# Attention and mixture-of-LoRA block on 8 cores: weights loaded group by group, the mean's product split and moved, second keys placed half by GpSimd

## What was changed

The loads of Wk and Wq for groups 1 to 3 become six transfers, one for each group, each followed by the x rows of the same number: wk1, wq1, x1, wk2, wq2, x2, wk3, wq3, x3. The x rows 0 go ahead of the mask of tile 0. The mask of tile 1 and `b` are issued only after the first DMAs of the keys. M for groups 1 to 3 becomes M for group 1 (128 columns) and M for groups 2 and 3 (256 columns); they stand behind the scores of unit 0 and of unit 1. The keys K of group 2 move up one unit. Half of the key pieces of group 1 (four of eight) are copied by POOL in unit 0 instead of by DMA. The keys of group 0 are taken piece by piece: DVE subtracts a pair of pieces as soon as ACT has copied it, and the first pair of scores waits for the first four low pieces only. DVE's bias from the mask moves behind the halves of the first queries. Many entries of the tables move by a unit. The products of `mean_of` by itself write another bank and keep their numbers; the new lists `WARM_IN`, `HALVES_FIRST`, `EXPS_FIRST`, `STAGES_FIRST` are empty, and the new branches `wq` and `ar` on POOL are not used by the tables.

```diff
-BEFORE = [("M", 0), ("K", 0), ("Q", 0, 0, WHOLE), ("M", 1)]
+BEFORE = [("M", 0), ("K", 0), ("Q", 0, 0, WHOLE)]
 PLAN = {
-    0: [("K", 1)],
-    1: [("K", 2)],
+    0: [("M", 1), ("K", 1), ("K", 2)],
+    1: [("M", 2)],
     2: [("Q", 0, 1, WHOLE)],
...
-    8: [("PV", 0, 0, 0)],
-    9: [("PV", 0, 0, 1)],
-    11: [("PV", 0, 1, WHOLE)],
-    12: [("Q", 1, 0, 0)],
+    9: [("PV", 0, 0, WHOLE)],
+    11: [("PV", 0, 1, 0)],
+    12: [("PV", 0, 1, 1)],
+    13: [("Q", 1, 0, 0)],
...
 PREPARE_LO = {
     0: [("centre", 1), ("stats", 0, 1), ("wq", 1), ("stats", 0, 2)],
-    1: [("centre", 2)],
-    2: [("stats", 0, 3)],
-    3: [("centre", 3), ("wq", 2)],
+    1: [("centre", 2), ("stats", 0, 3), ("wq", 2)],
+    2: [("centre", 3)],
...
 POOL = {
-    2: [("wv", 0), ("wv", 1)],
-    3: [("wv", 2), ("wv", 3)],
+    0: [("key1",)],
+    1: [("wv", 0), ("wv", 1)],
+    2: [("wv", 2)],
+    3: [("wv", 3)],
...
+                sp.dma_start(xrow0[:, 0, :], x_rows[0, :, 0, :]).then_inc(x0_loaded[0], 16)
                 sp.dma_start(mask_in[:, 0, :, :], mask_rows[0]).then_inc(loaded["mask0"], 16)
-                sp.dma_start(wq_raw[:, 1:G, LO, :, :], Wq[:, 1:G, :, :]).then_inc(loaded["wq123"], 16)
-                sp.dma_start(wk_raw[:, 1:G, LO, :, :], Wk[:, 1:G, :, :]).then_inc(loaded["wk123"], 16)
+                for g in range(1, G):
+                    sp.dma_start(wk_raw[:, g, LO, :, :], Wk[:, g, :, :]).then_inc(loaded[f"wk{g}"], 16)
+                    sp.dma_start(wq_raw[:, g, LO, :, :], Wq[:, g, :, :]).then_inc(loaded[f"wq{g}"], 16)
+                    sp.dma_start(xrow0[:, g, :], x_rows[0, :, g, :]).then_inc(x0_loaded[g], 16)
...
+                    for nth, (place, rows) in enumerate(key_blocks(g)):
+                        if g > 1 or nth >= HG:
+                            sp.dma_start(raw(place), raw(k_parts[rows, g % 2, :, :])).then_inc(keys_placed[g], 16)
+                    if g == 1:
+                        sp.dma_start(mask_in[:, 1, :, :], mask_rows[1]).then_inc(loaded["mask1"], 16)
+                        sp.dma_start(b_raw[:, :], Bb).then_inc(loaded["b"], 16)
...
-                            for place, rows in key_blocks(0):
+                            for nth, (place, rows) in enumerate(key_blocks(0)):
+                                dve.wait_ge(key0_hi, nth // 2 * 2 + 2)
                                 last = less(place[:, LO, :], psum[rows, 0:KEYS], place[:, HI, :])
+                                if nth == HG - 1:
+                                    last.then_inc(key0_lo, 1)
...
+                    elif what == "key1":
+
+                        pool.wait_ge(probs_normed, u + 1)
+                        pool.wait_ge(keys_zeroed, 1)
+                        pool.wait_ge(lo["K"], 2)
+                        for nth, (place, rows) in enumerate(key_blocks(1)):
+                            if nth < HG:
+                                nc.gpsimd.tensor_copy(place, raw(k_parts[rows, 1, :, :])).then_inc(keys_pooled, 1)
+                                pool.wait_ge(keys_pooled, nth + 1)
```

More of the change, by code:

```diff
@@ L539, in stage @@
                         pe.wait_ge(constants, 1)
-                        pe.wait_ge(loaded["wq0" if a[1] == 0 else "wq123"], 16)
-                        groups = slice(0, 1) if a[1] == 0 else slice(1, G)
+                        groups = MEANS[a[1]]
+                        for g in range(groups.start, groups.stop):
+                            pe.wait_ge(loaded[f"wq{g}"], 16)
                         cols = (groups.stop - groups.start) * P
```

193 lines of the change are left out of this document (113 added, 80 removed).

## The computation

```python
x = x + attention(layernorm(x), ctx, ctx, mask, Wq, Wk, Wv, Wo)
x = x + ffn(layernorm(x))

def attention(queries, keys, values, mask, Wq, Wk, Wv, Wo):   # 16 heads of 32
    q = einsum('bsd,hdk->bhsk', queries, Wq)
    k = einsum('bsd,hdk->bhsk', keys, Wk)                     # 154 keys
    v = einsum('bsd,hdk->bhsk', values, Wv)
    attn = einsum('bhsk,bhtk->bhst', q, k) / sqrt(32)
    attn = where(mask == 0, -inf, attn)
    o = einsum('bhst,bhtk->bhsk', softmax(attn), v)           # then heads side by side
    return einsum('bsd,ed->bse', o, Wo)

def mole(x, W, b, A, Bm, Rw):                                 # 3 experts of rank 8
    gates = softmax(einsum('bsd,de->bse', x, Rw))
    z = einsum('bsd,edr->ebsr', x, A) * gates
    return x @ W + b + einsum('ebsr,erh->bsh', z, Bm) / 8

def ffn(x): return mole(relu(mole(x, W1, b1, A1, B1, R1)), W2, b2, A2, B2, R2)
```

## The kernel as it stood

| core 4, us | busy | share of the span |
|---|---|---|
| PE | 352.1 | 95% |
| PEld | 285.5 | 77% |
| DVE | 182.6 | 49% |
| ACT | 158.0 | 43% |
| POOL | 97.7 | 26% |

### One profiled run, no edit

How to read it: one execution, slowest core, us unless ns; L and a number is a source line. 1 busy time by engine, 2 the same in 40 slices (tenths; PEclk the granted TensorE clock), 3 DMA queues, 4 the chain that set the end, 5 groups by cost and what they waited for, 6 DMA issues and landing times.

```text
span 370.8 us, 4885 instructions; the slowest of 8 cores (366.3 to 370.8 us)
## 1 busy us (share of the span) xinstructions
PE 352.1 (95%) x1674; PEld 285.5 (77%) x1674; DVE 182.6 (49%) x567; ACT 158.0 (43%) x457; POOL 97.7 (26%) x119
## 2 busy tenths in 40 slices
PE   7777899889999999999999999999999999999995
PEld 6656788768888887887878787877787778777774
DVE  3477799899898995334434432323531010101023
ACT  2636999998887895303313131311310010101020
POOL 9135787687555764001001000000000000000000
PEclk9988999999999999999999999999999999999999
DMA  7996215400003022009930000000030000000003
GB/s 120 256 306 164 62 26 198 146 0 2 1 3 115 1 76 97 0 2 276 342 119 0 0 3 0 0 0 2 0 115 0 0 2 0 0 0 2 0 0 113
DMA packets 12471, 23.59 MB, mean 64 GB/s; under 512 B 960, under 2 KB 3520, under 8 KB 11968
## 3 DMA queue, kind: packets, MB, share of 16 engines
q1 hardware_dynamic: 12448, 23.30, 21.1%
HBM read 20.25 MB, written 2.10 MB: 60 GB/s over the span
## 4 chain that ended last, share of the span: by engine, by line
PE 77%; DVE 9%; DMA 5%; SPq 4%; ACT 3%; issue 2%; DVEq 0%; ACTq 0%
PE bank L666 23%; PE bank L629 23%; PE bank L566 16%; PE bank L648 4%; DVE probs L1140 3%; DMA wq_raw<-Wq 3%; PE bank L480 3%; PE bank L637 2%; PE bank L490 2%; DMA xT_raw<-xT 2%; SPq L421 1%; ACT probs L881 1%; SPq L438 1%; PE bank L544 1%; PE bank L596 1%
## 5 line engine op out<-in xcount | busy, mean ns | idle before, releaser
L1170 DVE SCALAR_TENSOR_TENSOR hid_pair<-bank,hid_pair 128x512 fp32r<-128x512 f32 x30 | 20.7, 691 | 123.8 <-ACT hid_pair L922 123.8
L922 ACT ACTIVATE hid_pair<-bank 128x512 fp32r<-128x512 f32 x30 | 17.8, 598 | 145.4 <-PE bank L637 145.4
L629 PE MATMUL bank<-xnT,wf_late 128*128 128x512 f32 x312 | 76.9, 394 | 0.0
L666 PE MATMUL bank<-wf_late,hid_pair 128*128 128x512 f32 x288 | 70.7, 392 | 0.0
L629 PEld LDWEIGHTS bank<-xnT,wf_late 128*128 128x128 f32 x312 | 58.5, 187 | 15.3
L666 PEld LDWEIGHTS bank<-wf_late,hid_pair 128*128 128x128 f32 x288 | 54.0, 188 | 12.1
L881 ACT ACTIVATE probs<-probs,neg_top 128x154 f32<-128x154 f32 x128 | 52.4, 417 | 5.2 <-DVE neg_top L1140 5.2
L1140 DVE CUSTOM_DVE_ANT_0 probs<-bank,bias,rstd 128x154 f32<-128x154 f32 x128 | 40.7, 374 | 10.2 <-PE bank L480 9.4
L1338 POOL TENSOR_TENSOR normed<-probs,inv_total 128x512 f32<-128x512 f32 x32 | 33.8, 1056 | 16.3 <-DVE inv_total L1149 16.1
L480 PE MATMUL bank<-keys,qT 128*128 128x308 f32 x128 | 27.7, 328 | 5.1 <-DVE neg_top L1140 4.3
L1288 POOL TENSOR_TENSOR rstd<-var_eps,minus_half 128x1 f32<-128x1 f32 x16 | 10.3, 645 | 83.4 <-DVE var_eps L1059 64.0
(11 more groups left out here) (123 smaller groups left out, 489.6 us busy)
## 6 DMA issues: line engine op xcount, KB each, us to landing
wf_late_raw<-Wf SPq DMA_DIRECT2D x2, 2048.0 KB, 20.9
out<-xrow SPq DMA_DIRECT2D x8, 256.0 KB, 2.2
wf_late_raw<-Wf SPq DMA_DIRECT2D x1, 1536.0 KB, 12.9
xT_raw<-xT SPq DMA_DIRECT2D x4, 256.0 KB, 11.6
xrow<-x SPq DMA_DIRECT2D x4, 256.0 KB, 13.0
wv_raw<-Wv SPq DMA_DIRECT2D x1, 1024.0 KB, 18.3
xT_raw<-xT SPq DMA_DIRECT2D x1, 1024.0 KB, 6.6
wo_raw<-Wo SPq DMA_DIRECT2D x1, 1024.0 KB, 8.7
```

The lines of the kernel that those rows point to most:

```text
L629: pe.matmul(f1_bank[j % 2][:, :], wf(j, 0, i)[:, c * P:(c + 1) * P], xnT[:, k, c, :], start=(n == 0), stop=False)
L666: pe.matmul(y_bank[s][:, :], hid(j, i)[:, s * P:(s + 1) * P], wf(j, 1, k), start=(j == 0 and (i, k) == PARTS[0]), stop=False)
L922: nc.scalar.activation(hid(j, HI), f1_bank[j % 2][:, :], ACT.Relu).then_inc(h_hi, 1)
L1170: nc.vector.scalar_tensor_tensor(out=hid(j, LO), in0=f1_bank[j % 2][:, :], scalar=0.0, in1=raw(hid(j, HI)), op0=ALU.max, op1=ALU.subtract) ...
```

## On the chip

Change in run time: -1.4%.

The changed kernel took 367.58 us, the median of four runs; beside it the kernel before took 372.24. One of the four runs of each fell in a slower state of the chip (394.81 and 397.43 us); the others lie at 366.2 to 368.0 and at 370.6 to 373.5, and their ratio is 0.986, with an interval from 0.9817 to 0.9903. When the changed kernel was run again beside other kernels it took 368.43 us against 371.43, ratio 0.9928 [0.9907, 0.9948]. So it is faster by about 1%, 3 to 5 us, which is less than 2%.

A forecast was written before the change was run, and what follows sets the result against it. The slowest core's start of the value product, behind a chain of single waits, was taken as the bound. 3.6 us earlier there plus 0.5 in the middle, 4.1 off 372.6, less 1.6 to the median, gave 366.9 us; range 363.3 to 370.8.

The forecast's parts named there:

- First scores: Scores of unit 0 on core 4: start at 21.0 instead of 24.88 us, their DVE reading 3.8 us earlier.
- Pairwise keys: Group 0 keys before the first scores: DVE subtracts pairs behind ACT's copies and finishes 2.0 us earlier.
- M and the clock: Mean products after the first scores: 2.05 us for group 1, up to twice at 1.2 GHz; 2.5 for groups 2 and 3.
- The head start is spent by r2: DVE's reading of unit 2's scores: at 33.8 us against 33.35 before, no earlier than 32.9, the whole head start spent.
- The mask of tile 1 and `b`: Loads now issued between keys of groups 1 and 2: wanted later than 40 us, so counted as nothing.
- POOL's four copies: Group 1 key copies on POOL: 0.5 us each, 2 us in all, hidden before the reading of unit 3's scores.
- The middle: After the value product, up to 140 us: 0.5 us gained of 1.9 us of waits; best 1.5, worst a loss of 1.
- V to the end: Distance from the value product's start to the kernel's end: 321.5 to 322.5 us; growth would mean a loss in the middle.
- R3: Rival: Wq's last group lands after 28.2 us and holds up PE; slower than before from 32.3 on; chance 0.08.
- R1: Rival: gain spent as readings wait for `centre` and M; value product gains 0.4 to 2 us, 368.8 to 370.6; chance 0.22.
- R2: Rival: more than the sum, no 1.2 GHz stretch on the slowest core and 1.5 us in the middle, 364.2; chance 0.15.

The follow-up runs named there:

- old loads: Changed kernel with Wq and Wk of groups 1 to 3 in one transfer each, mask of tile 1 and `b` ahead of the keys' DMAs; 370.1 us, ratio 0.994.
- keys by DMA and `b` ahead: Changed kernel with all eight key pieces of group 1 placed by DMA, mask of tile 1 and `b` issued before the keys; 371.9 us, ratio 1.000.
- the eight products: Changed kernel with 8 more products of `mean_of` by itself behind the first query product; 366.7 us, ratio 0.988 to the kernel before.
- wk3 first: Changed kernel with POOL's low half of the last Wk ahead of the first normalisation and the four key copies; 368.3 us, ratio 0.992.
- the twelve: Changed kernel with 12 products of `mean_of` behind the first queries, POOL's last Wk half before normalisation, `b` before the keys; 370.6 us, ratio 0.995.
- keys by DMA: Changed kernel with all eight key pieces of group 1 placed by DMAs and none by POOL; 370.1 us, ratio 0.994.

## Review

### Why the prediction was right, and where its steps were not

The forecast of 366.9 us, its sign and its size came out (367.58; 368.43 when run again), and so did the shape: S0 first, the head start spent by r2, won again by V. In part that is luck: sizes that were off cancelled, and one move that the gain needs had been put at nothing. The steps:

- **First scores.** "S0 at 21.0" came at 20.10; with loads 1.4 us earlier that is 0.5 later than forecast (3.31 us behind the first queries where 2.8 was taken). DVE's low halves of the keys end 0.9 us behind ACT's copies, where 0.65 was taken. r0 came 3.1 us earlier, the loads apart, and not 3.8. Pairwise keys, 2.0 us: 1.87 measured.
- **M and the clock.** Taken at 2.05 to 4.1 us, M for group 1 took 1.91 at 1.2 GHz and 1.05 at 2.4, so the 2.05 of the earlier trace rows, which the sum took for the time at 2.4 GHz, was twice that; the profile gives 1.00 for that early stretch too, and what slowed the product there stays open. For 256 columns I took 2.5 with 2.05 as the least; it took 1.89. The lower clock came where the prediction allowed it, and lasted over both K products too (4.57 us), which the sum had at 3.2. Two wrong sizes, M too long and K too short, so cancelled in part: S1 was to end 5.9 to 7.9 us behind M's start, and ended 6.7 behind it.
- **The head start is spent by r2, then won again.** The readings on DVE, core 4:

```profile
21.50 0.38 DVE L1177 CUSTOM_DVE_ANT_0 probs<-bank,bias,rstd 128x154 f32<-128x154 f32 x1
...
28.04 0.38 DVE L1177 CUSTOM_DVE_ANT_0 probs<-bank,bias,rstd 128x154 f32<-128x154 f32 x1 [1.29 <-PE bank L495]
...
32.31 0.36 DVE L1177 CUSTOM_DVE_ANT_0 probs<-bank,bias,rstd 128x154 f32<-128x154 f32 x1
...
41.38 0.38 DVE L1177 CUSTOM_DVE_ANT_0 probs<-bank,bias,rstd 128x154 f32<-128x154 f32 x1 [0.28 <-PE bank L495]
```

  From r2 to r5 it is 9.07 us where 9.3 was taken and 12.8 was before; r5 to V is 2.18 for 2.2. r2 at 32.31 is below my 32.9 only by the earlier loads. V was to be 3.6 us earlier: D says 3.3 on core 4 and 3.5 in the mean.
- **The mask of tile 1 and `b`: "nothing". This step failed.** I asked when they are wanted and not what they were in the way of. In the kernel before, `b` was in flight until 37.4 us on core 4 and until 31.5 to 36.5 on the others, and the keys' DMAs began at 27.5 to 32.9. On core 5 the eighth key DMA took 4.4 us to land, in which `b` landed, and S4 started 1.5 us behind `b`; on the other cores where S4 waited, the eighth landed 1.9 to 2.3 us after its issue, so there the row of eight issues set it. Four instead of eight end only the second of these. With the keys some 3 us earlier `b` would have been in the way on most cores: with the new loads and `b` ahead of the keys, in two kernels, S4 waited 0.9 to 3.8 us for them on 11 of 16 cores, and one of the two was as slow as the kernel before. With the old loads and `b` ahead, in two kernels too, it waited on none of 16. So, as far as these four executions show, it is with the new order of loads that `b` must move; the prediction, which had that order, put the move at nothing. I had put the vanished wait for keys down to "four instead of eight", 2.7 us.
- **POOL's four copies: "hidden".** They took 0.57 us each (0.5 taken) and did hold up K3 by 0.48 us on all cores, which the prediction did not have; with that wait removed the next one took its place, so nothing was lost in V. What they gave was also not where I put it: with all eight by DMA, D was the same, and the loss of 1.8 us came behind V through `b`.
- **The middle**, 0.5 us: about 0.2 measured between the two kernels, and not by the new tables, which were worth nothing on a core where the clock did not fall; where the 0.2 come from stays open. What the new tables took away was the fall of the clock at 61 to 64 us, seen on three of 24 cores with the old ones, and that was not in the sum.
- **V to the end**, 321.5 to 322.5: held on four cores (322.2 to 322.4), the slowest, core 4, among them; cores 0, 2, 6 and 7 have 322.8 to 324.3. By the prediction's own sign that would be a loss in the middle; on cores 0 and 7 it lies in the last stores (below), and only on 2 and 6, with 0.6 and 0.9 us, between V and the last product.
- **The rivals.** R3 was right to be small: M for groups 2 and 3 did not wait on any core of either execution of the changed kernel. (The loads that its last part now has ahead, and the whole of Wq had not, are three of Wk and two of x rows, five as the 1280 KB say, and not two of Wk, one of Wq and two of x rows.) The Trainium skill ("DMA: Bandwidth & Descriptors") gives the batching rule in its section Bandwidth and, in "Anatomy of one DMA", the fit for one DMA that GpSimd issues, from which nine transfers instead of five were estimated to cost 8 us more. Here SP issues them, and the runs do not agree: in two kernels that both have the mask of tile 1 and `b` among the loads, Wv landed at 25.2 to 30.1 us behind five transfers (mean 28.2, old loads) and at 24.6 to 31.7 behind nine (mean 28.3, keys by DMA and `b` ahead). So their number cost nothing that can be seen there. R1's mechanism, each reading behind a `centre`, showed as 0.64 us at the first one only. R2's full clock came by itself on one core of 16 (core 5 of the second execution, M 1.05 us after an idle 2.92) and not on the slowest; the eight products brought it on four of eight cores, on seven of eight with wk3 first, and the twelve on all eight.

What follows for the gain as a whole: it is no sum of its parts. Taking one part out of the changed kernel cost 1.9 us of D (pairs), 1.0 (loads), 2.1 (`b` and the keys) or 1.8 us behind V (keys by DMA), more than the 3.5 in all, and the pairs put alone into the kernel before gave nothing, since another wait stood ready at each place.

### What to carry to other kernels

When a load is moved, list what is queued behind it as well as who wants it: here a large transfer that nobody needed yet was the thing that small, urgent ones waited for, and it was better issued behind them. Read a chain of single waits as a set: removing one may give nothing. And where the granted clock falls after idle time, put a price on the gap itself: here harmless products in it gave 1.8 us, the removal of a wait nothing.
